# Mixtures of experts: GpSimd issues a block's scatter ahead of the gather, not behind it

**Trace summary.** The page is one execution under the profiler, slowest core; times in us unless marked ns, Lnnn a source line. Parts: engine busy times, 40 slices in busy tenths (PEclk is TensorE's granted clock), DMA queues, the critical chain, the costliest instruction groups (busy, mean ns, idle before and its releaser), DMA issues. The chain is left out here.

```text
span 2396.3 us, 37716 instructions
## 1 busy us (share of the span) xinstructions
PE 1834.1 (77%) x13042; PEld 1446.0 (60%) x13042; DVE 1488.8 (62%) x4089; ACT 1111.7 (46%) x2315; POOL 647.7 (27%) x507
## 2 busy tenths in 40 slices
PE   4888838783764757757888797788779786599997
PEld 2555637783442434435565586555558664499997
DVE  3755465663666957756767564677756523588885
ACT  0333314562216846645655333566533332176664
POOL 1000013763551011023322111333211011136553
PEclk8988857997896968878999899899889999599999
DMA  3000016885110010010000101000010111377773
GB/s 97 15 6 6 2 58 180 198 189 127 44 44 27 1 60 15 1 41 1 1 1 1 38 1 41 1 1 1 1 38 1 42 35 55 120 228 219 227 229 77
DMA packets 51716, 147.94 MB, mean 62 GB/s; under 512 B 10824, under 2 KB 25680, under 8 KB 47440
## 3 DMA queue, kind: packets, MB, share of 16 engines
q1 hardware_dynamic: 33872, 121.50, 15.1%
q0 software_dynamic: 17664, 24.13, 5.9%
HBM read 124.63 MB, written 20.97 MB: 61 GB/s over the span
## 5 line engine op out<-in xcount | busy, mean ns | idle before, releaser
L1880 DVE TENSOR_TENSOR f_weights_low<-f_weights_raw,f_weights_high 128x1024 fp32r<-128x1024 f32 (+2 forms) x115 | 171.4, 1491 | 69.4 <-ACT f_weights_high L1799 68.7
L1757 PE MATMUL f_bank<-f_x_high,f_weights_high 128*128 128x256 f32 x690 | 205.0, 297 | 10.3 <-DVE f_weights_low L1880 5.7
L1757 PE MATMUL f_bank<-f_x_low,f_weights_high 128*128 128x256 f32 x690 | 200.7, 291 | 0.0
L1757 PE MATMUL f_bank<-f_x_high,f_weights_low 128*128 128x256 f32 x690 | 200.6, 291 | 0.0
L1648 POOL DMA_INDIRECT f_rows_got<-rows,f_source x92 | 136.1, 1479 | 131.6 <-DVE f_target L1964 89.6
L365 ACT ACTIVATE x_probsT<-x_scores_turned 128x768 f32<-128x768 f32 (+1 forms) x128 | 98.8, 772 | 156.4 <-PE x_scores_turned L322 85.7
L520 ACT ACTIVATE a_probs<-a_masked,a_negmax 128x128 f32<-128x128 f32 (+1 forms) x256 | 113.4, 444 | 123.0 <-DVE a_negmax L508 123.0
L1799 ACT CAST f_weights_high<-f_weights_raw 128x1024 fp32r<-128x1024 f32 (+2 forms) x115 | 145.2, 1264 | 6.4 <-DMA f_weights_raw<-in_L_experts 5.3
L1757 PEld LDWEIGHTS f_bank<-f_x_high,f_weights_high 128*128 128x128 f32 x690 | 138.3, 200 | 11.4 <-issue 7.1
L1757 PEld LDWEIGHTS f_bank<-f_x_low,f_weights_high 128*128 128x128 f32 x690 | 138.3, 200 | 0.0
L1757 PEld LDWEIGHTS f_bank<-f_x_high,f_weights_low 128*128 128x128 f32 x690 | 137.9, 200 | 0.0
(11 more groups left out here) (453 smaller groups left out, 5641.7 us busy)
## 6 DMA issues: line engine op xcount, KB each, us to landing
f_weights_raw<-in_L_experts SPq DMA_DIRECT2D x23, 1408.0 KB, 6.8
f_weights_raw<-in_L_experts SPq DMA_DIRECT2D x23, 768.0 KB, 6.0
f_weights_raw<-in_L_experts SPq DMA_DIRECT2D x23, 514.0 KB, 4.0
f_weights_raw<-in_L_experts SPq DMA_DIRECT2D x23, 512.0 KB, 4.8
x_ctxT<-in_ctxT SPq DMA_DIRECT2D x36, 256.0 KB, 2.7
f_wqkv_raw<-in_L_wqkv SPq DMA_DIRECT2D x3, 1536.0 KB, 6.5
rows<-f_ln_out SPq DMA_DIRECT2D x8, 512.0 KB, 2.7
w_ffn_weights<-in_L_ffn SPq DMA_DIRECT2D x4, 768.0 KB, 4.3
```

What stands on the lines that cost most here:

```text
L1757: ins = nc.tensor.matmul(bank[:, f % 2 * BLOCK:(f % 2 + 1) * BLOCK], a[b % 2][:, at:at + P], m[:, b % 2, k, :], start=(k == 0 and i == 0), ...
L1880: nc.vector.tensor_tensor(wL[b % 2][:, columns], raw[b % 2][:, columns], wH[b % 2][:, columns].bitcast(F32), ALU.subtract).then_inc(sem["w ...
```

**Starting point.**

| what | value |
|---|---|
| median of 3 runs | 2404.24 us |
| profiled execution | 2398.39 us (span 2396.3 us) |
| busy, whole span | PE 77%, PEld 60%, DVE 62%, ACT 46%, POOL 27% |
| layer 0's blocks, 400 to 450 us | PE busy 43.5 of 50 us, POOL 36.1, DMA share 0.84, PE clock 0.97 |
| layer 3's blocks, 2180 to 2240 us | PE busy 60.0 of 60 us, POOL 35.8, DMA share 0.74, PE clock 1.00 |
| gather, issue to landing, min/median/max | 400 to 560 us: 2.8/4.1/6.5 us; 2120 to 2340 us: 3.3/6.3/10.1 us |
| scatter, issue to landing, min/median/max | 400 to 556 us: 3.8/5.3/8.4 us; 2120 to 2340 us: 3.7/4.1/5.3 us |
| TensorE waiting for a gather (L1738) | layer 0: 24.9 us in 11 waits; 2090 us to the end: none |
| a turn in layer 3 | starts at 2155.17 us; the `y` of the block computed before it is complete at 2157.54 us |
| last four blocks' scatters of layer 0 | first issues at 559.30, 566.61, 572.86, 579.21 us |

**Task.**

```python
scores = softmax(xf @ gate_w.T)                       # xf: 2048 x 256
expert_weights, expert_indices = top_k(scores, 2)     # normalised to sum 1
for e in range(8):
    xe = where(flat_idx == e, x_rep, 0.0)             # the tokens of expert e
    h = silu(xe @ w1[e].T) * (xe @ w3[e].T)           # hidden width 704
    y = y + where(flat_idx == e, h @ w2[e].T, 0.0)
x = x + sum(y * expert_weights)
```

**Change tried.** The two calls in GpSimd's loop change places. The instructions, their number and their waits stay; the gather of block b+3 now follows the scatter of block b-1, where it followed that of block b-2. The scatter of the last block and the first three gathers stand where they stood.

```diff
                 for b in range(3):
                     gather(b)
                 for b in range(BLOCKS):
+                    if b:
+                        scatter(b - 1)
                     if b + 3 < BLOCKS:
                         gather(b + 3)
-                    if b:
-                        scatter(b - 1)
                 scatter(BLOCKS - 1)
```

**Predicted.** The prediction took a scatter-to-scatter loop, shortened from three blocks to two, to bound both layers' pace. It summed 2404 + 19 (layer 0) + 19 (layer 3) to about 2442 us, range 2420 to 2460.

**After the run.** The kernel now needs 4.5% more time.

The changed kernel takes 2507.89 us (median of 4 runs, 2506.35 to 2511.78), the kernel before 2403.95 us beside it. The ratio is 1.0449, with a 95% interval of 1.0408 to 1.0491: 104 us slower, where 2442 us (2420 to 2460) was forecast, 38 us slower. The profiled span is 2505.2 us against 2396.3 us.

The account below looks back on a forecast made before the run.

Parts of the forecast that it names:

- The loop and the direction: Scatter(b-1), gather(b+3), turn(b+3), down(b+1), scatter(b+1): loop spans two blocks, not three; slower by over 0.2% given 0.92.
- 19 us for each layer: Layer 0: some 26 us lost less about 7 regained; layer 3: likely value between 21 us and no cost.
- The landing in layer 3: Layer 3, second gather's issue to landing: 6.3 us by the median; with 4 us the change would cost nothing.
- layer 3's loop: Layer 3: 5.7, 6.3, 14.8 and 0.3 us make 27.1 us, half 13.55 us, 1.2 us more a block.
- The clock: TensorE in layer 0's new gaps: its clock may fall, which would add to the time; no size given.
- From turn to `y`: TensorE, turn to the loop's complete y: 8.8 us in layer 0, 14.8 us in layer 3.
- Layer 0's sum: Layer 0: loop of 19.3 us, half 9.65 us, 1.5 us more a block over 18 blocks; net +19 us.
- the stretch from scatter to turn: Layer 0, from a scatter's start to its gather's landing, where the turn begins: 10.2 us.
- The 7 us that the prediction let come back at the end: End of layer 0: about 7 us regained, as the last scatters no longer stand in a backlog.
- The way to the other side: Gathers land in about 2.8 and 3.3 us, layer 3 keeps pace, layer 0's tail shortens: 2405 us; within 0.2% given 0.05.

**Why the prediction was right in kind and wrong in size.**

**The main cause.** The swap puts the gather of block b+3 behind the scatter of block b-1, which waits for a `y` one block newer. Scatter, gather, landing, turn, up and down, `y` and the next-but-one scatter become a closed loop over two blocks, and TensorE waits in every second block: 113.3 us in all ahead of its turns, against 24.9 before. Measured, the loop is 21.4 us in layer 0 and 30.8 us in layer 3 (means; 20.5 to 22.3 and 30.5 to 31.5), so the pace is 10.72 and 15.40 us a block against 8.19 and 12.38. From first to last scatter this makes 50.9 and 55.1 us of the 108.9 us by which the profiled span grew. When the gather was moved one block nearer still, so that the loop spans one block, the paces rose to 18.96 and 25.07 us and the kernel took 2873.56 us. With the wait for the new `y` kept but the scatter's issue put behind the gather, it took 2405.60 us against 2403.32, with landings of 2.8 to 4.4 us in layer 3. So the wait for the newer `y` hurts only together with the scatter that stands between it and the gather.

**The loop and the direction: right.** The prediction named this loop, divided its latency by two and forecast a loss in both layers. With the change in layer 0 alone the kernel took 2456.49 us, 53 us more than before and about half of the 104, so the two losses add up. What failed are sizes of terms: it forecast 19 us for each layer, and they lost 50.9 and 55.1.

**The landing in layer 3: the term that was most mis-sized.** The prediction added layer 3's loop up to 27.1 us; it is 30.8. For a gather's way from issue to landing it took 6.3 us, the median over all gathers, and leaned to less. That median mixes two halves: before the change the first half of a gather lands in 3.3 to 4.5 us, the second in 8.1 to 10.1. TensorE needs both. After the change the second half of a gather that TensorE waits for some 4 us took 8.0 to 9.1 us. It counts from the issue, which takes 2.4 us itself, and the gather is under way beside the weight load of 1408 KB. With most of each weight load left out, so that the engines worked on old weights (one run with each order), the second halves landed in 3.1 to 5.4 us, the waits for them were 1.3 us at most, so that the clock no longer fell either, and layer 3's loss fell from 55.1 to 9.4 us. The Trainium skill's page "DMA: Bandwidth & Descriptors", section "SWDGE vs HWDGE vs iDMA", says that GpSimd's and SyncE's transfers feed different queues inside each DMA engine and that the engine takes turns between them; a gather slowed by a load issued from another engine agrees with that.

**The clock: named, but left out of the sum.** The prediction said that the clock may fall in layer 0's gaps and put no number on it, and it had no fall in layer 3. After each wait in layer 0 (6.7 to 7.3 us, the last 9.8) the granted clock was 0.50 over the next 3 us; after each of the nine long ones in layer 3 (3.9 to 5.0 us) it was 0.50 to 0.64 over the next 3 us and 0.79 to 1.00 over the 3 behind them. From turn to `y` took 10.3 us in layer 0, where the prediction had 8.8, and 16.3 us in layer 3, where it had 14.8. With TensorE kept busy by extra transposes of the identity through most of each wait the kernel took 2487.64 us: about 20 us were the clock.

**Layer 0's sum: 19 us forecast, 50.9 measured.** Its pace was forecast at 9.65 us and is 10.72, over 18 blocks 19 us more than forecast. With TensorE kept busy in its waits the pace was 10.07 us, so 0.65 us of the 1.07 are the clock. Much of the rest is the stretch from scatter to turn, 10.8 us from 414.07 to 424.88 us where 10.2 were taken: the second half of a gather that TensorE waits for landed in 4.3 to 4.9 us, the last one aside, where 4.1 was taken. The 7 us that the prediction let come back at the end did not: from scatter 18 to 22 are 36.5 us against 31.0 before, because scatter 18 is now followed by a gather of which the last turn waits, which then stands a full loop behind: scatter 20 starts 23.8 us after scatter 18.

**The way to the other side.** The prediction's case against itself, no loss, asked for gathers as fast as the fastest, 2.8 to 3.3 us. In layer 3 that is the right condition: the kernel with the wait for the new `y` ahead of the gather and the scatter behind it has landings of 2.8 to 4.4 us and no loss there. In layer 0 it is not enough: with most of each weight load left out the second halves that TensorE waits for landed in 2.8 us in most blocks, and the changed order still cost 51.5 us.

**What to carry to other kernels.**

In a queue that serves both ends of a pipeline, count how many blocks lie between an issue that waits for the newest result and the issue that feeds the next one: the latency of the loop divided by that number is a floor for the pace, and reordering two calls can change the number without changing any wait. In this kernel it pays to issue what feeds the pipeline ahead of what empties it. And price a landing by the last of its parts and in the phase in which it will run, not by the median of all of them.

**What the runs showed of the hardware that was not expected.**

In the changed kernel the same gather instruction takes GpSimd 0.98 us at 2222.74 us, where VectorE is idle, and 2.40 us at 2210.93 us, beside VectorE's splits of the weights from SBUF to SBUF (1.62 us each). It is 2.4 us with most of each weight load left out too, in either order, so the size of the loads doesn't cause it. No run here took VectorE's work away to isolate it.

Moving the gather one block nearer than in the change made its landing faster, 2.8 us in place of 8.3 in layer 3: with the engines waiting longer, VectorE was idle when it ran, and the last weight load had been issued 6.9 us ahead of it. A loop's latency measured at one pace is not that of another.
